# A frequency-domain convolution: TensorE adds up the complex product inside the inverse transform, and real and imaginary parts share one instruction

## The chip, the core and the metric

The kernel runs on one core of one Trainium2 chip. The metric is the device time of one execution in microseconds (us). Three runs of the kernel before took 1038.53, 1036.26 and 1037.77 us; the median is 1037.77 us. PE is TensorE, PEld its weight load, DVE is VectorE, ACT is ScalarE, POOL is GpSimd, SP issues transfers.

## The reference

The program is a decoder of two layers on an input of 2 x 1024 tokens of width 256. What the change touches is the first mixer of layer 0, a Hyena convolution. Projections and a short convolution give three sequences x0, x1, v of 1024 tokens. A filter h of two orders is drawn by a small network and scaled by a decay. Then, for each of two orders, the running sequence is convolved with h along the tokens and multiplied by x0 (or x1):

```
v = conv(v, h[0]) * x0      # order 0
v = conv(v, h[1]) * x1      # order 1
out = v @ w_out.T + b_out
```

The convolution is done by transforms: with V and H the spectra of v and h, Y = V * H for complex numbers, that is

```
Yre = Vre * Hre - Vim * Him
Yim = Vre * Him + Vim * Hre
```

and an inverse transform of Y. After it stand a layer norm, a cross attention, a slot mixer, a second attention, a second cross attention and a mixture of experts; none of them is edited.

## The kernel before

All data are 32-bit floats. The 1024 tokens are cut into 8 blocks of 128, and a vector operation works on a tile of 128 partitions x 512 (two batches of 256). The transform has 8 classes of frequencies, worked on in 4 pairs, in the order (0,7), (3,4), (1,6), (2,5). A pair goes through these steps:

1. `even_sums` (POOL, L438 and L439) makes the sums of the even blocks, `sum_odds` (DVE, L461) those of the odd blocks; `split` (DVE, L473 to L484) adds and subtracts the two, real and imaginary parts apart. `mix_evens` and `start_evens` run once ahead of four pairs.
2. `forward` (PE, L774 to L777) makes the spectrum of each class: a complex product with the transform FW, four matmuls of 128x128 by 128x512, two for the real part and two for the imaginary part, into two banks of PSUM.
3. For the filter, `keep` (ACT, L819) copies the spectra to HS. For the signal, `multiply` (DVE, L921) makes the four real products of V and H, four instructions for a class, into the tile T; T holds one pair, so `multiply` of the next pair waits until the inverse transform has read this one, class by class.
4. `join` (POOL, L868 and L869) subtracts and adds those products: two instructions for a class.
5. `inverse` (PE, again L774 to L777, with IV) does four matmuls for a class; `hold` (ACT, L827) copies the result to Z.
6. `sum_pair` (POOL, L876) and `sum_too` (DVE, L931) add and subtract the two classes of a pair into Q; after two pairs `combine` (L756) does the same across pairs into G; `start_sums` (ACT), `gather` (DVE, L940 and L947) and four additions on POOL (L903) make the eight blocks of the result, and `update` (DVE, L954; POOL, L906) multiplies them by x0 or x1.

Each engine runs its own list in the order in which the code is written, and semaphores hold it where it needs another engine. PE's list for an order is: forward of pair 0, forward 1, inverse 0, forward 2, inverse 1, forward 3, inverse 2, inverse 3. DVE's list is: mix_evens, split 0, split 1, multiply 0, split 2, multiply 1, split 3, multiply 2, sum_too 1, combine, multiply 3, sum_too 2, gather, sum_too 3, combine, gather, update. The convolution has two orders one after the other; the filter's four pairs run ahead of them.

## Time and profile before

| what | us |
|---|---|
| median of three runs | 1037.77 |
| the profiled execution | 1035.01 |
| its span, first to last instruction | 1033.2 |
| filter transforms and the start of order 0 | 99.0 to 136.0 |
| order 0: PE's first forward matmul to the end of its last inverse | 136.01 to 204.18 |
| order 0: sums, gathering and update after it | 204.18 to 234.10 |
| order 1: start | 234.10 to 247.05 |
| order 1: PE's first forward matmul to the end of its last inverse | 247.05 to 314.72 |
| order 1: the rest, and the change of stage | 314.72 to 344 |

A forward or inverse class is four matmuls; each has two records in the trace, so a line of the code with 16 classes has 32 records. The ends of matmuls are modelled (a record of 0.59 us overlaps the next), so paces are read from the distance between starts. The view by stretches gives the mean granted clock of TensorE as a share of its upper level, 2.4 GHz; 0.50 is the lower level, 1.2 GHz.

### The profile page before, as it was taken

How to read it: one execution, taken by the hardware profiler on the slowest of the kernel's cores; microseconds unless marked ns; L12 is line 12 of the kernel's file. 1: busy time of each engine (PE TensorE's matmuls, PEld its weight loads, DVE VectorE, ACT ScalarE, POOL GpSimd, SP SyncE). 2: the span in 40 equal slices, each digit the busy share in tenths (PEclk: the TensorE clock that was granted, in tenths of full speed). 3: DMA queues.
4: the chain of work that ended last, by engine and by line, in shares of the span. 5: the costliest groups of instructions: out<-in, count | busy, mean ns of one | idle time of the engine just before them, and what ended most of it. 6: DMA issues, size and time to landing. Idle time of an engine off the chain costs nothing. (4 is left out here: it accounts for less than half of the span.)

```text
span 1033.2 us, 13200 instructions
## 1 busy us (share of the span) xinstructions
PE 815.9 (79%) x3469; PEld 564.2 (55%) x3469; DVE 685.9 (66%) x1572; ACT 421.4 (41%) x986; POOL 424.5 (41%) x352
## 2 busy tenths in 40 slices
PE   7795977805971786866885788999989999999982
PEld 2343333302430564644453666478878888888851
DVE  4887598999899757656598766556324433335666
ACT  5463401311031354523202335146646666666653
POOL 0630446464757400030055310567737710017774
PEclk9898989956996899888997987999999999999996
DMA  7000000000020133100599165258858855568865
GB/s 268 1 1 15 1 0 0 1 0 0 0 82 0 31 93 89 43 0 1 193 410 408 62 274 253 77 184 246 266 183 248 260 163 161 163 175 266 263 185 155
DMA packets 88959, 134.89 MB, mean 131 GB/s; under 512 B 14104, under 2 KB 72280, under 8 KB 87610
## 3 DMA queue, kind: packets, MB, share of 16 engines
q1 hardware_dynamic: 51938, 83.66, 24.5%
q0 software_dynamic: 9216, 25.18, 7.8%
q10 hardware_dynamic: 27736, 25.22, 7.1%
q8 instruction: 33, 0.54, 0.2%
q14 instruction: 36, 0.29, 0.1%
HBM read 68.87 MB, written 65.14 MB: 130 GB/s over the span
## 5 line engine op out<-in xcount | busy, mean ns | idle before, releaser
L2121 PE MATMUL PS<-EW,ex_xgT 128*128 x756 | 195.7, 382 | 0.6 <-ACT ex_xgT L2187 0.6
L2358 DVE TENSOR_TENSOR IV<-IV,PS 128x128 f32<-128x128 f32 x189 | 54.4, 288 | 145.2 <-ACT IV L2193 142.4
L2121 PEld LDWEIGHTS PS<-EW,ex_xgT 128*128 128x128 f32 x756 | 129.5, 191 | 11.2 <-issue 1.3
L1983 POOL DMA_INDIRECT sorted<-X,ex_row x96 | 98.0, 1021 | 82.5 <-DVE ex_row L2281 53.9
L2134 PE MATMUL PS<-EW,IV 128*128 x378 | 112.8, 381 | 0.2 <-DVE IV L2364 0.2
L2187 ACT ACTIVATE ex_xgT<-PS 128x256 f32<-128x256 f32 x189 | 72.3, 383 | 90.4 <-ACT zeros L2199 83.0
L1991 POOL DMA_INDIRECT IV<-outputs,ex_row x64 | 62.6, 978 | 112.5 <-DMA outputs<-zeros 93.6
L2199 ACT ACTIVATE zeros<-PS 128x256 f32<-128x256 f32 x189 | 72.4, 383 | 29.6 <-PE PS L2134 29.1
L2134 PEld LDWEIGHTS PS<-EW,IV 128*128 128x128 f32 x378 | 71.9, 191 | 10.7 <-issue 1.0
L2106 PE MATMUL PS<-ident,ex_xg 128*128 128x128 f32 x378 | 72.3, 274 | 4.5 <-DMA ex_xg<-sorted 3.9
L2364 DVE COPY IV<-PS 128x128 f32<-128x128 f32 x189 | 54.6, 289 | 24.3 <-PE PS L2128 23.5
L2106 PEld LDWEIGHTS PS<-ident,ex_xg 128*128 128x128 f32 x378 | 53.2, 141 | 23.6 <-DMA ex_xg<-sorted 4.3
L249 PE MATMUL PS<-FW,ident 128*128 128x512 f32 x12 | 11.0, 1074 | 61.6 <-DVE cv_sums L452 34.5
L827 ACT ACTIVATE cv_z<-PS 128x512 f32<-128x512 f32 x32 | 16.9, 599 | 104.7 <-PE PS L777 65.8
L2193 ACT ACTIVATE IV<-PS 128x128 f32<-128x128 f32 x189 | 52.4, 277 | 5.1 <-PE PS L2121 5.1
L2128 PE MATMUL PS<-ident,IV 128*128 128x128 f32 x189 | 51.7, 273 | 0.0
L868 POOL TENSOR_TENSOR cv_t<-cv_t 128x512 f32<-128x512 f32 x16 | 23.6, 1474 | 65.7 <-DVE cv_t L921 65.7
L331 PE MATMUL PS<-ident,X 128*128 128x128 f32 x160 | 25.7, 295 | 28.3 <-DVE X L309 17.9
L567 PE MATMUL PS<-XT,pj_w 128*128 128x512 f32 x96 | 46.4, 640 | 0.0
L667 DVE SCALAR_TENSOR_TENSOR pj_taps<-pj_padded,cols,pj_taps 128x2048 f32<-128x2048 f32 x12 | 40.4, 3370 | 7.1 <-ACT pj_taps L647 6.9
L921 DVE TENSOR_TENSOR cv_t<-PS,cv_hs 128x512 f32<-128x512 f32 x64 | 39.3, 679 | 6.5 <-PE PS L777 6.4
L285 DVE TENSOR_TENSOR X<-PS,X 128x512 f32<-128x512 f32 x40 | 27.2, 680 | 22.3 <-PE PS L1025 6.8
(395 smaller groups left out, 1761.9 us busy)
## 6 DMA issues: line engine op xcount, KB each, us to landing
ex_xg<-sorted SPq DMA_DIRECT2D x189, 128.0 KB
outputs<-zeros ACTq DMA_DIRECT2D x189, 128.0 KB, 2.8
sorted<-zeros SPq DMA_DIRECT2D x2, 6656.0 KB, 40.8
EW<-in_experts SPq DMA_DIRECT2D x8, 1536.0 KB, 21.4
sorted<-zeros SPq DMA_DIRECT2D x1, 11776.0 KB, 48.3
XT<-in_xT SPq DMA_DIRECT2D x4, 512.0 KB, 8.6
X<-in_x SPq DMA_DIRECT2D x4, 512.0 KB, 5.5
out<-X SPq DMA_DIRECT2D x4, 512.0 KB, 3.4
```

The costliest lines, as they stand in the source:

```text
L567: ins = t.matmul(m.PS[:, n % 4, :], W[:, k, c * P:(c + 1) * P], m.XT[:, k, g * BANK:(g + 1) * BANK], start=k == 0, stop=k == KD - 1)
L1983: pool.indirect_dma_start(m.sorted[b][:, :], bass.IndirectOffsetOnAxis(ap=row[:, i, k:k + 1], axis=0), m.X[:, i, :], None).then_inc(spread ...
L1991: pool.indirect_dma_start(yg(n), None, m.outputs[b][:, :], bass.IndirectOffsetOnAxis(ap=row[:, i, k:k + 1], axis=0)).then_inc(fetched[n % ...
L2106: ins = t.transpose(m.PS[:, XB + j % 2, k * P:(k + 1) * P], XG[:, j % RING, k * P:(k + 1) * P], m.ident[:, :])
L2121: ins = t.matmul(m.PS[:, GB + j % 2, 0:D], XGT[:, j % 2, k, :], weights_of(j, k * D), start=k == 0, stop=k == KD - 1)
L2128: t.transpose(m.PS[:, TB + j % 2, 0:P], HG[:, j % 2, :], m.ident[:, :]).then_inc(h_turned, 1)
L2134: t.matmul(m.PS[:, DB + j % 2, 0:D], HGT[:, j % 2, :], weights_of(j, 2 * D), start=True, stop=True).then_inc(downed, 1)
L2187: a.activation(XGT[:, j % 2, :, :], m.PS[:, j % 2, 0:KD * P].rearrange("p (k t) -> p k t", k=KD), ACT.Copy).then_inc(x_ready, 1)
L2193: a.activation(SG[:, j % 2, :], m.PS[:, 2 + j % 2, 0:P], ACT.Silu).then_inc(silued, 1)
L2199: a.activation(Y[:, j % STORES, :], m.PS[:, 6 + j % 2, 0:D], ACT.Copy).then_inc(y_ready, 1)
L2358: v.tensor_tensor(HG[:, j % 2, :], SG[:, j % 2, :], m.PS[:, 2 + j % 2, P:2 * P], ALU.mult).then_inc(h_ready, 1)
L2364: v.tensor_copy(HGT[:, j % 2, :], m.PS[:, 4 + j % 2, 0:P]).then_inc(hT_ready, 1)
```

## The change

POOL's `join` is gone. `multiply` writes the four products with the sign of Vim*Him turned (one wide instruction for both parts times Hre, one for Vre times Him, one for Vim times minus Him), and `inverse` reads all four: for each of the two output banks four matmuls accumulate instead of two, so a class takes eight matmuls. Waits on `joined` become waits on `products`, which a class now raises by three.

The rest puts real and imaginary parts side by side in memory, and where two instructions of 128x512 had the same operation on both parts, one instruction of 128x1024 does both: `even_sums` (two to one), the sums and differences of `split` (four to two, and for even pairs the two ahead of them to one), `sum_pair` and `sum_too` (four to two for a pair), and half of `combine`. To make the operations equal, signs move into the tables of `gather` and into the choice of transform plane in `forward` and `inverse`. `forward` now waits for both halves of `split`.

```diff
 def even_sums(pool, m, cv, n):
...
-    re, im = (cv.U(n)[:, 1, z, :] for z in range(2))
     j = ORDER[n % PAIRS]
-    base, c, s = (cv.PLUS, cv.C0, cv.S0) if j in (0, 3) else (cv.MINUS, cv.C1, cv.S1)
-    pool.tensor_tensor(re, base, c, ALU.add if j < 2 else ALU.subtract).then_inc(cv.evened, 1)
-    pool.tensor_tensor(im, s, cv.W4, ALU.add if j < 2 else ALU.subtract).then_inc(cv.evened, 1)
+    half = 0 if j in (0, 3) else 1
+    pool.tensor_tensor(cv.U(n)[:, 2:4, :], cv.bases[half], cv.turned[half], ALU.add if j < 2 else ALU.subtract).then_inc(cv.evened, 1)
...
 def split(v, m, cv, n):
...
-    one, two = cv.U(n)[:, 0, :, :], cv.U(n)[:, 1, :, :]
-    v.tensor_tensor(one[:, 0, :], two[:, 0, :], cv.ODD[:, 0, :], ALU.add).then_inc(cv.halves, 1)
-    v.tensor_tensor(one[:, 1, :], cv.ODD[:, 1, :], two[:, 1, :], ALU.subtract).then_inc(cv.halves, 1)
-    v.wait_ge(cv.halves, 4 * n + 2)
-    v.tensor_tensor(two[:, 0, :], two[:, 0, :], cv.ODD[:, 0, :], ALU.subtract).then_inc(cv.halves, 1)
-    v.tensor_tensor(two[:, 1, :], cv.ODD[:, 1, :], two[:, 1, :], ALU.add).then_inc(cv.halves, 1)
+    sums, differences = cv.U(n)[:, 0:2, :], cv.U(n)[:, 2:4, :]
+    v.tensor_tensor(sums, differences, cv.ODD[:, :, :], ALU.add).then_inc(cv.halves, 1)
+    v.wait_ge(cv.halves, 2 * n + 1)
+    v.tensor_tensor(differences, differences, cv.ODD[:, :, :], ALU.subtract).then_inc(cv.halves, 1)
...
             for to in which:
-                x, op, y = terms[to]
-                eng.tensor_tensor(G[to], x, y, op).then_inc(combined, 1)
+                op = (ALU.add, ALU.subtract)[to % 2]
+                if to < 2:
+                    eng.tensor_tensor(GS[:, 2 * to:2 * to + 2, :], one[:, 0:2, :], two[:, 0:2, :], op).then_inc(combined, 2)
+                else:
+                    for z in range(2):
+                        eng.tensor_tensor(GS[:, 2 * to + z, :], one[:, 2 + z, :], two[:, 3 - z, :], op).then_inc(combined, 1)
...
                 def inverse(r):
                     for i, c in enumerate(classes(r)):
-                        t.wait_ge(joined, 4 * r + 2 * i + 2)
+                        t.wait_ge(products, 6 * r + 3 * i + 3)
                         if r >= 1:
                             t.wait_ge(held, 4 * r - 2 + 2 * i)
-                        complex_product(4 + 2 * i, IV, c, T[:, i, 0, :], T[:, i, 2, :], 1).then_inc(inverses, 1)
+                        rr, ir, ri, ii = (T[:, i, n, :] for n in range(4))
+                        plus, minus = (1, 2) if i else (2, 1)
+                        for n, (plane, x) in enumerate(((0, rr), (0, ii), (minus, ri), (minus, ir))):
+                            t.matmul(m.PS[:, 4 + 2 * i, :], IV[:, c, plane, :], x, start=n == 0, stop=n == 3)
+                        for n, (plane, x) in enumerate(((0, ri), (0, ir), (plus, rr), (plus, ii))):
+                            ins = t.matmul(m.PS[:, 5 + 2 * i, :], IV[:, c, plane, :], x, start=n == 0, stop=n == 3)
+                        ins.then_inc(inverses, 1)
...
-                    join(r)
                     even_sums(pool, m, cv, n + 2)
-                    join(r + 1)
                     even_sums(pool, m, cv, n + 3)
                     sum_pair(r)
-                    join(r + 2)
-                    join(r + 3)
-                    sum_pair(r + 2, (0, 2))
-                    sum_pair(r + 3, (0, 2))
-                    combine(pool, 2 * o + 1, (6, 7))
+                    sum_pair(r + 2, (0,))
+                    sum_pair(r + 3, (0,))
+                    combine(pool, 2 * o + 1, (3,))
...
-                        h = [HS[:, c, z, o * D:(o + 1) * D].unsqueeze(1).to_broadcast([P, B, D]) for z in range(2)]
-                        for to, (vz, hz) in enumerate(((0, 0), (1, 1), (0, 1), (1, 0))):
-                            v.tensor_tensor(T[:, i, to, :].rearrange("p (b n) -> p b n", b=B),
-                                            m.PS[:, 2 * i + vz, :].rearrange("p (b n) -> p b n", b=B),
-                                            h[hz], ALU.mult).then_inc(products, 1)
+                        v.tensor_tensor(both(T[:, i, 0:2, :]), both(m.PS[:, 2 * i:2 * i + 2, :]),
+                                        re.to_broadcast([P, 2 * B, D]), ALU.mult).then_inc(products, 1)
+                        v.tensor_tensor(one(T[:, i, 2, :]), one(m.PS[:, 2 * i, :]), im.to_broadcast([P, B, D]),
+                                        ALU.mult).then_inc(products, 1)
+                        v.scalar_tensor_tensor(one(T[:, i, 3, :]), one(m.PS[:, 2 * i + 1, :]), -1.0, im.to_broadcast([P, B, D]),
+                                               ALU.mult, ALU.mult).then_inc(products, 1)
```

On PE, before, order 0: the last forward class ahead of the first inverse (it reads the tile X) and the two classes of that inverse (they read T, named cv_t):

```order
L774 MATMUL PS<-X,FW 128x512 [waits cv_products,cv_halves]
L775 MATMUL PS<-X,FW 128x512
L776 MATMUL PS<-X,FW 128x512
L777 MATMUL PS<-X,FW 128x512
L774 MATMUL PS<-cv_t,IV 128x512 [waits cv_joined]
L775 MATMUL PS<-cv_t,IV 128x512
L776 MATMUL PS<-cv_t,IV 128x512
L777 MATMUL PS<-cv_t,IV 128x512
L774 MATMUL PS<-cv_t,IV 128x512 [waits cv_joined]
L775 MATMUL PS<-cv_t,IV 128x512
L776 MATMUL PS<-cv_t,IV 128x512
L777 MATMUL PS<-cv_t,IV 128x512
```

The same place on PE in the changed kernel:

```order
L771 MATMUL PS<-X,FW 128x512 [waits cv_products,cv_halves]
L772 MATMUL PS<-X,FW 128x512
L773 MATMUL PS<-X,FW 128x512
L774 MATMUL PS<-X,FW 128x512
L794 MATMUL PS<-cv_t,IV 128x512 [waits cv_products]
L794 MATMUL PS<-cv_t,IV 128x512 x3
L796 MATMUL PS<-cv_t,IV 128x512 x4
L794 MATMUL PS<-cv_t,IV 128x512 [waits cv_products]
L794 MATMUL PS<-cv_t,IV 128x512 x3
L796 MATMUL PS<-cv_t,IV 128x512 x4
```

An inverse class has eight matmuls in place of four and waits for DVE's products in place of POOL's joins; the forward classes and the order of classes stay.

On POOL, before, order 0, from the second class of join 1 to join 2 (cv_t is T, cv_q is Q, cv_z is Z, X holds the halves of split):

```order
L868 TENSOR_TENSOR cv_t<-cv_t 128x512 [waits cv_products]
L869 TENSOR_TENSOR cv_t<-cv_t 128x512
L438 TENSOR_TENSOR X<-cv_sums 128x512 [waits cv_spectra]
L439 TENSOR_TENSOR X<-cv_sums 128x512
L876 TENSOR_TENSOR cv_q<-cv_z 128x512 [waits cv_held]
L876 TENSOR_TENSOR cv_q<-cv_z 128x512 x3
L868 TENSOR_TENSOR cv_t<-cv_t 128x512 [waits cv_products]
L869 TENSOR_TENSOR cv_t<-cv_t 128x512
L868 TENSOR_TENSOR cv_t<-cv_t 128x512 [waits cv_products]
L869 TENSOR_TENSOR cv_t<-cv_t 128x512
```

POOL's whole list for order 0 after start_evens, in the changed kernel:

```order
L438 TENSOR_TENSOR X<-cv_sums 128x1024 x4
L873 TENSOR_TENSOR cv_q<-cv_z 128x1024 x4
L753 TENSOR_TENSOR cv_sums<-cv_q 128x512 x2
L895 TENSOR_TENSOR XT<-XT,cv_t 128x512 x4
L898 TENSOR_TENSOR V<-XT,V 128x512 x2
```

The sixteen joins of an order are gone, and the even sums and pair sums stand in instructions twice as wide, half as many.

## Rows read from the trace of the kernel before

**Rows 1.** The page, part 1: busy us (share of span) and instructions of each engine.

```profile
PE 815.9 (79%) x3469; PEld 564.2 (55%) x3469; DVE 685.9 (66%) x1572; ACT 421.4 (41%) x986; POOL 424.5 (41%) x352
```

**Rows 2.** Stretches of two orders: length, busy us of engines, granted clock, DMA share, GB/s.

```profile
136.01:204.18 68.17, 60.36 (x128) 25.65 (x128) 60.74 (x73) 12.89 (x25) 38.69 (x26) 0.93 0.00 0
204.18:234.10 29.92, 0.16 (x1) 0.00 (x0) 29.78 (x30) 5.79 (x12) 18.50 (x12) 0.55 0.00 0
...
247.05:314.72 67.67, 59.87 (x128) 25.46 (x128) 60.75 (x73) 12.90 (x25) 38.68 (x26) 0.94 0.09 31
```

**Rows 3.** The same view, of the first 16 forward matmuls of each order.

```profile
136.01:151.36 15.35, 15.35 (x33) 6.84 (x34) 14.31 (x20) 2.19 (x4) 6.61 (x5) 0.90 0.00 0
...
247.05:263.19 16.14, 16.14 (x32) 7.09 (x33) 14.30 (x20) 2.19 (x4) 6.59 (x5) 0.86 0.00 0
```

**Rows 4.** Groups by line, PE, 122 to 344 us: records, busy, mean ns, idle before.

```profile
L777 PE MATMUL PS<-cv_t,IV 128*128 128x512 f32 x32 | 16.3, 592 | 0.0
```

**Rows 5.** Timeline, PE and its weight load, order 0: start, length, instruction, idle before.

```profile
151.36 1.02 PE L774 MATMUL PS<-cv_t,IV 128*128 128x512 f32 x2
151.36 0.19 PEld L774 LDWEIGHTS PS<-cv_t,IV 128*128 128x128 f32 x1 [0.24 <-issue]
...
160.26 1.10 PE L774 MATMUL PS<-X,FW 128*128 128x512 f32 x2 [1.87 <-DVE cv_t L921]
...
177.82 2.05 PE L774 MATMUL PS<-X,FW 128*128 128x512 f32 x2 [3.59 <-DVE cv_t L921]
...
196.37 1.12 PE L774 MATMUL PS<-cv_t,IV 128*128 128x512 f32 x2 [1.78 <-POOL cv_t L869]
...
200.64 1.12 PE L774 MATMUL PS<-cv_t,IV 128*128 128x512 f32 x2 [0.57 <-POOL cv_t L869]
...
203.32 1.02 PE L777 MATMUL PS<-cv_t,IV 128*128 128x512 f32 x2
```

**Rows 6.** Timeline, DVE, filter stage and order 0.

```profile
88.96 4.73 DVE L667 SCALAR_TENSOR_TENSOR pj_taps<-pj_padded,cols,pj_taps 128x2048 f32<-128x2048 f32 x2
...
101.27 2.50 DVE L461 SCALAR_TENSOR_TENSOR cv_sums<-X,cv_sums 128x512 f32<-128x512 f32 x4 [4.17 <-ACT cv_sums L416]
...
133.33 1.29 DVE L473 TENSOR_TENSOR cv_odd<-cv_sums 128x512 f32<-128x512 f32 x2
...
144.69 2.48 DVE L921 TENSOR_TENSOR cv_t<-PS,cv_hs 128x512 f32<-128x512 f32 x4 [0.88 <-PE PS L777]
...
147.09 5.70 DVE L461 SCALAR_TENSOR_TENSOR cv_sums<-V,cv_sums 128x512 f32<-128x512 f32 x4
...
168.59 1.67 DVE L480 TENSOR_TENSOR X<-X,cv_odd 128x512 f32<-128x512 f32 x1 [3.68 <-POOL X L439]
...
179.99 4.75 DVE L931 TENSOR_TENSOR cv_q<-cv_z 128x512 f32<-128x512 f32 x4
...
199.38 8.59 DVE L947 SCALAR_TENSOR_TENSOR XT<-cv_sums,XT 128x512 f32<-128x512 f32 x7
...
210.28 5.83 DVE L756 TENSOR_TENSOR cv_sums<-cv_q 128x512 f32<-128x512 f32 x6
```

**Rows 7.** Timeline, POOL and ACT, order 0.

```profile
145.12 1.27 POOL L869 TENSOR_TENSOR cv_t<-cv_t 128x512 f32<-128x512 f32 x1
...
148.86 1.71 POOL L869 TENSOR_TENSOR cv_t<-cv_t 128x512 f32<-128x512 f32 x1
...
191.19 1.08 ACT L827 ACTIVATE cv_z<-PS 128x512 f32<-128x512 f32 x2 [14.30 <-PE PS L777]
...
204.02 2.07 ACT L827 ACTIVATE cv_z<-PS 128x512 f32<-128x512 f32 x4 [4.17 <-POOL cv_q L876]
```

**Rows 8.** Groups by line and shape, POOL, whole span.

```profile
L1002 POOL TENSOR_TENSOR X<-X,ho_bias 128x512 f32<-128x512 f32 x8 | 9.9, 1277 | 6.8 <-POOLq L760 6.8
...
L1438 POOL TENSOR_TENSOR X<-X,su_bo 128x4096 f32<-128x4096 f32 x1 | 8.8, 8844 | 0.0
```

**Rows 9.** Waits from 344 us on: who waited for whom, us, times, longest.

```profile
POOL X L1002 <- POOLq L760: 6.8, 1, 6.8
```

More of the change, by code:

```diff
@@ L736, in hyena_convolve @@
         order_step = sem("order_step")
-        kept, products, joined, inverses, held, sums, combined, started, scaled, pool_added, added, pool_updated = (
-            sem(n) for n in ("kept", "products", "joined", "inverses", "held", "sums", "combined", "started", "scaled",
+        kept, products, inverses, held, sums, combined, started, scaled, pool_added, added, pool_updated = (
+            sem(n) for n in ("kept", "products", "inverses", "held", "sums", "combined", "started", "scaled",
                              "pool_added", "added", "pool_updated"))
         def combine(eng, k, which):
-            eng.wait_ge(sums, 8 * (k + 1))
+            eng.wait_ge(sums, 4 * (k + 1))
             if k:
@@ L780, in forward @@
                     for i, c in enumerate(classes(n)):
-                        t.wait_ge(halves, 4 * n + 2 * i + 2)
+                        t.wait_ge(halves, 2 * n + 2)
                         if 0 < n <= PAIRS:
@@ L799, in _ @@
                     if o:
-                        t.wait_ge(products, 8 * PAIRS * o)
+                        t.wait_ge(products, 6 * PAIRS * o)
                         t.wait_ge(cv.mixed, 4 * (o + 1) + 4)
@@ L807, in _ @@
                             inverse(PAIRS * o + s - 1)
-                t.wait_ge(products, 8 * PAIRS * ORDERS)
+                t.wait_ge(products, 6 * PAIRS * ORDERS)
                 t.wait_ge(added, PER_ORDER * ORDERS)
@@ L824, in hold @@
                         if r >= 1 and i == 0:
-                            a.wait_ge(sums, 4 * r)
+                            a.wait_ge(sums, 2 * r)
                         for z in range(2):
@@ L862, in _, with sum_pair @@
                 cv.own = Steps(pool, order_step)
-                def join(r):
-                    for i in range(2):
-                        pool.wait_ge(products, 8 * r + 4 * i + 4)
-                        pool.tensor_tensor(T[:, i, 0, :], T[:, i, 0, :], T[:, i, 1, :], ALU.subtract).then_inc(joined, 1)
-                        pool.tensor_tensor(T[:, i, 2, :], T[:, i, 2, :], T[:, i, 3, :], ALU.add).then_inc(joined, 1)
-                def sum_pair(r, which=(0, 1, 2, 3)):
+                def sum_pair(r, which=(0, 1)):
                     pool.wait_ge(held, 4 * (r + 1))
@@ L918, in multiply @@
                             v.wait_ge(inverses, 2 * r - 1 + i)
-                        h = [HS[:, c, z, o * D:(o + 1) * D].unsqueeze(1).to_broadcast([P, B, D]) for z in range(2)]
-                        for to, (vz, hz) in enumerate(((0, 0), (1, 1), (0, 1), (1, 0))):
-                            v.tensor_tensor(T[:, i, to, :].rearrange("p (b n) -> p b n", b=B),
-                                            m.PS[:, 2 * i + vz, :].rearrange("p (b n) -> p b n", b=B),
-                                            h[hz], ALU.mult).then_inc(products, 1)
+                        re, im = (HS[:, c, z, o * D:(o + 1) * D].unsqueeze(1) for z in range(2))
+                        both = lambda x: x.rearrange("p r (b n) -> p (r b) n", b=B)
+                        one = lambda x: x.rearrange("p (b n) -> p b n", b=B)
+                        v.tensor_tensor(both(T[:, i, 0:2, :]), both(m.PS[:, 2 * i:2 * i + 2, :]),
[4 more added lines that the diff above has]
+                                               ALU.mult, ALU.mult).then_inc(products, 1)
                 def sum_too(r, which):
@@ L930, in sum_too @@
                     for to in which:
-                        v.tensor_tensor(Q[:, r % 2, to, :], Z[:, 0, to // 2, :], Z[:, 1, to // 2, :],
-                                        SUM_OPS[to]).then_inc(sums, 1)
+                        v.tensor_tensor(Q[:, r % 2, 2 * to:2 * to + 2, :], Z[:, 0, :, :], Z[:, 1, :, :], SUM_OPS[to]).then_inc(sums, 1)
                 def gather(k):
@@ L970, in _ @@
                     r = PAIRS * o
-                    sum_too(r + 1, (0, 1, 2, 3))
-                    combine(v, 2 * o, range(8))
+                    sum_too(r + 1, (0, 1))
+                    combine(v, 2 * o, range(4))
                     multiply(r + 3)
-                    sum_too(r + 2, (1, 3))
+                    sum_too(r + 2, (1,))
                     gather(2 * o)
-                    sum_too(r + 3, (1, 3))
-                    combine(v, 2 * o + 1, range(6))
+                    sum_too(r + 3, (1,))
+                    combine(v, 2 * o + 1, range(3))
                     gather(2 * o + 1)
```

54 lines of the change are left out of this document (26 added, 28 removed).

## The prediction

> **What bounds the kernel now.** I read the page's busy shares first: PE leads with 79%, DVE has 66%, POOL 41% [rows 1]. Those are means over a decoder of many stages and say nothing about this one, so the next view is the one by stretches, cut at the convolution. The reader is to see three things in it. In the two long stretches (136.01 to 204.18, 247.05 to 314.72) PE is busy for 60.4 of 68.2 us and DVE for 60.7: neither is full, and neither has much to give [rows 2]. In the stretch after each, PE has nothing and DVE is full: 29.8 of 29.9 us [rows 2]. And POOL, 38.7 us busy in a long stretch, is never full.
>
> The timeline of PE says who waits for whom. PE stands still before a forward pair because `multiply` on DVE has not emptied the bank (1.87 and 3.59 us), and before an inverse because `join` on POOL is not done (1.78 and 0.57) [rows 5]. DVE in turn is stretched by POOL: four `sum_odds` take 2.50 us with POOL idle and 5.70 beside it, and it waits 3.68 us for POOL's even sums, which stand behind joins in POOL's queue [rows 6]. So before the change the order is a loop over DVE, POOL and PE in which DVE and POOL set the pace and PE has about 13 us of slack per order: its 64 matmuls at full pace need 54.9 us of the 68.2. The pace: a weight load of 0.19 us and 0.24 us until the next are one pass, 0.43 us; a matmul is two passes, 0.86 us; a class of four 3.43 us [rows 5].
>
> **The change, part by part.**
>
> *PE.* An inverse class has eight matmuls instead of four. All 16 inverse classes are on PE's list with the same shape as now, and none of the 32 records of the inverse line that is listed has idle time before it; they show 592 ns each, the modelled length of a pass at full pace [rows 4]. So 64 more matmuls at 0.86 us, 27.5 us per order, 55 in all. An order's list becomes 32 forward and 64 inverse matmuls, 96 x 0.858 = 82.4 us. To this comes the slow start: the first 16 forward matmuls need 13.7 us at full pace and took 15.35 and 16.14 [rows 3], 1.6 and 2.4 us more, at a mean granted clock of 0.90 and 0.86. PE is as idle before them as now, so I keep both. PE's chain is then 84.0 and 84.8 us, if it never waits.
>
> *Does PE wait?* Follow order 0. Inverse 0 class 0 runs for 6.87 us and frees its half of T; `multiply` 1 class 0 follows on DVE, then waits for class 1, because T has one pair. That class ends 6.87 us later; DVE needs about 0.3 us to see it and 2.4 us for the products (2.48 before [rows 6]; now three instructions, one twice as wide). Meanwhile PE does forward 2 class 0, 3.43 us, which needs only products that ended 4 us ago. So products of class 1 are ready some 0.7 us before forward 2 class 1 asks for them. The next inverse has its data too. The same holds for each later pair; before inverse 3 class 1 a whole inverse class covers the products. The cover is thin (0.7 us, twice per order): if `multiply` took 3.5 us, PE would lose under 1 us each time. `split` of the next pair follows `multiply` on DVE and has over 13 us until PE wants it. The even sums no longer stand behind joins. DVE has about 4 us of idle time in each pair, so sums and the first `combine` are hidden as well. PE never waits, and DVE and POOL no longer set anything in this stretch.
>
> The growth: 84.0 against 68.17 is +15.9 us in order 0; 84.8 against 67.67 is +17.2 in order 1 [rows 2, 3].
>
> *Start of an order.* `forward` now waits for both halves. Before, PE starts 2.7 us after `split` does (133.33 [rows 6] to 136.01 [rows 2]). Now three wide instructions stand ahead. A wide one: two of 128x2048 take 4.73 us, four of 512 take 2.50 [rows 6], or 1.09 ns per further element, so 1024 take about 1.15 us between starts. Three and two semaphore hops of 0.1 make 3.65: +0.95 us per order. The scramble of `mix_evens` and `sum_odds` with POOL ahead of it does the same work on the same port, so I leave its end at 133.33; +-1 us.
>
> *After the last inverse.* Before, `hold` had to copy both classes after PE's end (2.07 us), because Z was still held by older sums [rows 7]; now class 0 is copied during class 1 and only 1.08 us is left (the price of one class [rows 7]). Then `sum_too` 3 and `sum_pair` 3, one wide instruction each. For POOL 512 elements take 1.277 us and 4096 take 8.84 [rows 8], 2.11 ns per further element, so 1024 take 2.36 us; with DVE's 1.15 that is 3.5 if they exclude each other, 2.4 if they don't. Before, the combine on DVE began at 210.28 [rows 6], 4.2 us after `hold` ended. I take 3.5. The gather of the first half, 8.59 us long [rows 6] and before in the way of these sums, is done while inverse 3 runs. `combine` itself: two wide, two narrow on DVE and two on POOL, as much port time as its 5.83 us now. Gather and update behind it are the same instructions. Together -1.0 -0.7 and a margin of 0.2 for the starts: -1.5 us per order.
>
> The Trainium skill, page "SBUF — State Buffer", section "Who interferes with whom", states that VectorE with two SBUF inputs and GpSimd reading SBUF take turns on one port pair, each for its whole instruction. The trace agrees: POOL's 1.27 us become 1.71 beside such a DVE instruction, DVE's 2.50 become 5.70, and `multiply`, which has one input in PSUM, stays at 2.48 with POOL busy beside it [rows 6, 7]. By the rule the last sums are the 3.5 us taken; without it they are 2.4 and an order ends 1.1 us earlier. It speaks against the wide POOL instructions, which keep DVE off twice as long at a meeting; the sum of both queues does not change by that.
>
> *Filter stage.* Two splits stand in DVE's full queue before 99 us, each some 0.15 us shorter: -0.3 us. After it PE's filter transforms run back to back and hide the rest. No DMA is issued or moved; behind the convolution the next stage begins at a barrier (POOL's first instruction there waits for it, 6.8 us [rows 9]), so a later end is passed on in full.
>
> *Sum.* Order 0: 0.95 + 15.9 - 1.5 = 15.3. Order 1: 0.95 + 17.2 - 1.5 = 16.6. With -0.3: +31.6 us. The profiled execution took 1035.01 us (span 1033.2), so 1066.6; the median of the runs is 2.8 us higher, which would be 1069.4. I say **1068 us**.
>
> **Rivals.**
>
> *DVE and POOL stay the bound, and the kernel gets faster.* What speaks for it is what the joins cost DVE now: per order 3.2 us on `sum_odds` (5.70 for 2.50), about 2.2 on the two steps behind them, 3.7 of waiting for even sums, 2.35 on `sum_too` 1 (4.75 for 2.4), 1.1 on `sum_too` 2 and 3.2 on the first of the seven gathers [rows 6]: about 16 us per order, 32 in all, and 1006 us. It needs PE to hide the extra matmuls. PE's chain exceeds that of DVE by 31 us per order (15 lost, 16 not gained); over 64 inverse matmuls that is 0.49 each, so it decides where an inverse matmul costs under about 0.37 us. One could hope so because pairs of matmuls now use the same plane of IV. Against it: the weight load is busy for 0.19 of each 0.43 us pass and sits idle for the rest [rows 5], so it isn't what sets the pace. Chance 0.05.
>
> *Partly hidden.* PE's chain as above, but the head or the tail gives more: a PE that starts at full clock (-4 us in all), sums that don't exclude each other (-2), a gather less crowded by POOL (up to -3 per order). 1056 to 1062 us. Chance 0.10.
>
> *The clock goes the other way.* If the lower level, at half the pace, held for the whole of the first two forward pairs of an order, as in stretches at 0.50 now, an order would grow by another 11 to 12 us: 1080 to 1092. Against it: PE reached 0.94 and 0.93 in stretches with pauses [rows 2], and now it has none. Chance 0.05.
>
> *The change doesn't do what it says*, so that an inverse still waits for POOL: its list has no join left, so I give it nothing.
>
> **How the numbers follow.** The forecast, a PE chain without waits, has 0.80 and its own range 1062 to 1074 (+-1 us at each start and tail, the 2.8 us between profile and median). The stated range takes in most of the partly hidden case: 1055 to 1076. What a measurement of this kernel can tell from no change is about 0.2%, 2 us. Faster has the 0.05 of the first rival, slower 0.94 from the other cases, and 0.01 is left for a balance of the two.
>
> **What would show it.** Right: PE from the first forward matmul to the last inverse takes 84 to 85 us in each order with no idle gap over 1 us, granted clock about 0.97; `multiply` waits for the inverse in PE's name, 4 us at a time; POOL's busy time falls by some 45 us; `sum_odds` of pairs 2 and 3 take 2.5 us; the tail from the last inverse to the end of the update is 28 to 29 us. Wrong: matmuls of the inverse closer together than 0.8 us, a PE that waits for products for more than 2 us, or an order that ends with DVE full and PE done early.

## The result and the profile after

The changed kernel takes 1069.29 us (median of 4 runs, 1063.88 to 1073.39) against 1037.01 of the kernel before: ratio 1.0311, 95% interval 1.0247 to 1.0374. It is slower by 32.3 us, and its time is 1.3 us above the forecast. The profiled execution took 1073.39 us (span 1071.6), 38.4 more than the profiled one of before.

The page's busy line of the changed kernel [rows 1 for before]:

```profile
PE 866.9 (81%) x3597; PEld 589.1 (55%) x3597; DVE 659.9 (62%) x1510; ACT 422.2 (39%) x986; POOL 365.9 (34%) x300
```

PE has 51 us more, POOL 58.6 and DVE 26 less: work has left two engines and the third has become the path. The view by stretches, cut at the first forward matmul of an order, the end of its last inverse, and the start of the next order's even terms (for order 1, the end of the convolution). Columns as in [rows 2]:

```profile
139.06:224.10 85.04, 85.04 (x192) 37.34 (x192) 51.37 (x55) 13.94 (x26) 12.54 (x5) 0.97 0.00 0
224.10:252.64 28.54, 0.16 (x1) 0.00 (x0) 24.84 (x22) 4.97 (x9) 18.97 (x11) 0.59 0.00 0
266.80:351.12 84.32, 84.32 (x192) 37.09 (x192) 51.36 (x55) 13.94 (x26) 12.54 (x5) 0.98 0.08 25
351.12:379.23 28.11, 3.96 (x6) 1.26 (x6) 23.78 (x22) 3.27 (x6) 16.82 (x10) 0.58 0.00 0
```

In both long stretches PE is busy for all of the 85.04 and 84.32 us, at a granted clock of 0.97 and 0.98; before it was 60.4 of 68.2 [rows 2]. DVE falls from 60.7 to 51.4 and now waits. The timeline of PE in order 0 (start, length, instruction, idle time before it) shows how the 85 us are made:

```profile
139.06 2.08 PE L771 MATMUL PS<-X,FW 128*128 128x512 f32 x2 [10.27 <-DVE X L480]
140.93 1.91 PE L772 MATMUL PS<-X,FW 128*128 128x512 f32 x2
142.64 1.79 PE L773 MATMUL PS<-X,FW 128*128 128x512 f32 x2
144.27 1.02 PE L774 MATMUL PS<-X,FW 128*128 128x512 f32 x2
...
155.43 3.60 PE L794 MATMUL PS<-cv_t,IV 128*128 128x512 f32 x8
158.86 3.60 PE L796 MATMUL PS<-cv_t,IV 128*128 128x512 f32 x8
162.29 3.60 PE L794 MATMUL PS<-cv_t,IV 128*128 128x512 f32 x8
```

One idle gap, ahead of the first matmul; three matmuls at about half pace; from then on one every 0.86 us, and an inverse class in two pieces of 3.43 us. The 1.78 and 3.59 us that PE lost on products and joins [rows 5] are gone. The other side of it, on VectorE and then on GpSimd:

```profile
151.10 2.49 DVE L460 SCALAR_TENSOR_TENSOR cv_sums<-V,cv_sums 128x512 f32<-128x512 f32 x4
...
169.43 1.22 DVE L914 TENSOR_TENSOR cv_t<-PS,cv_hs 128x1024 f32<-128x1024 f32 x1 [4.45 <-PE PS L796]
...
171.77 4.42 DVE L474 TENSOR_TENSOR cv_odd<-cv_sums 128x512 f32<-128x512 f32 x2
...
225.41 1.23 DVE L927 TENSOR_TENSOR cv_q<-cv_z 128x1024 f32<-128x1024 f32 x1 [6.01 <-ACT cv_z L831]
228.92 4.53 DVE L750 TENSOR_TENSOR cv_sums<-cv_q 128x1024 f32<-128x1024 f32 x2 [2.29 <-POOL cv_q L873]
```

```profile
170.52 5.12 POOL L873 TENSOR_TENSOR cv_q<-cv_z 128x1024 f32<-128x1024 f32 x2 [12.15 <-ACT cv_z L831]
...
225.46 3.38 POOL L873 TENSOR_TENSOR cv_q<-cv_z 128x1024 f32<-128x1024 f32 x1 [11.36 <-ACT cv_z L831]
```

`sum_odds` takes 2.49 us where the joins made it 5.70 [rows 6], and `multiply` waits 4.45 us for the inverse: VectorE got its time back and has no use for it. Where a wide GpSimd instruction runs, VectorE still stands: two instructions of 0.69 us take 4.42.

One landmark serves all comparisons below, the first instruction behind the convolution's barrier, on GpSimd. Its start is called the end of the convolution. In the changed kernel:

```profile
379.23 6.18 POOL L997 TENSOR_TENSOR X<-X,ho_bias 128x512 f32<-128x512 f32 x5 [6.75 <-POOLq L757]
```

Before it stands at 344.20: the convolution has grown by 35.03 us. What lies behind is unedited, and took 689.0 us before and 692.4 after. The table has the ends of the convolution, from one profile for each row, and the times of all kernels. e3_half_inverse leaves out half of the products in each inverse, so its output is not the convolution:

| kernel | matmuls of an inverse class | end of convolution, us | median, us | ratio to before (95%) |
|---|---|---|---|---|
| before | 4 | 344.20 | 1036.94 to 1037.88 | |
| after | 8 | 379.23 | 1069.29 | 1.0311 (1.0247 to 1.0374) |
| e1_pe_join_narrow | 8 | 373.47 | 1057.79 | 1.0219 (1.0172 to 1.0265) |
| e2_wide_only | 4 | 345.19 | 1043.25 | 1.0054 (1.0036 to 1.0071) |
| e3_half_inverse | 4 | 325.45 | 1022.12 | 0.9846 (0.9827 to 0.9864) |
| e4_six_matmuls | 6 | 351.61 | 1043.17 | 1.0052 (1.0035 to 1.0070) |
| e5_warm_after | 8 | 371.16 | 1061.95 | 1.0239 (1.0209 to 1.0268) |
| e6_warm_before | 4 | 340.79 | 1028.08 | 0.9905 (0.9890 to 0.9920) |
| e7_pure_delay | 4 | 378.54 | 1063.86 | 1.0247 (1.0223 to 1.0271) |
| e8_after_again | 8 | 378.85 | 1074.36 | 1.0352 (1.0333 to 1.0370) |
| e9_wide_dve_warm | 4 | 331.57 | 1023.36 | 0.9853 (0.9829 to 0.9876) |
| e10_wide_warm | 4 | 338.23 | 1029.05 | 0.9927 (0.9912 to 0.9941) |
| e11_wide_dve | 4 | 336.15 | 1032.26 | 0.9945 (0.9920 to 0.9970) |
| e12_before_again | 4 | 344.77 | 1037.18 | 0.9993 (0.9983 to 1.0004) |

### The profile page after: what moved, and what is told of

The parts are those of the page before. It is cut to its first block and busy times, and to the rows that moved or that the text cites. A ratio compares the mean times of both kernels' runs of the same rounds, so it can differ in the third digit from the quotient of the medians.

```text
span 1071.6 us, 13345 instructions
## 1 busy us (share of the span) xinstructions
PE 866.9 (81%) x3597; PEld 589.1 (55%) x3597; DVE 659.9 (62%) x1510; ACT 422.2 (39%) x986; POOL 365.9 (34%) x300
## 5 line engine op out<-in xcount | busy, mean ns | idle before, releaser
L873 POOL TENSOR_TENSOR cv_q<-cv_z 128x1024 f32<-128x1024 f32 x8 | 21.7, 2728 | 119.2 <-ACT cv_z L831 119.2
L794 PE MATMUL PS<-cv_t,IV 128*128 128x512 f32 x128 | 57.5, 592 | 0.0
L796 PE MATMUL PS<-cv_t,IV 128*128 128x512 f32 x128 | 57.5, 592 | 0.0
L914 DVE TENSOR_TENSOR cv_t<-PS,cv_hs 128x1024 f32<-128x1024 f32 x16 | 19.6, 1225 | 56.4 <-PE PS L796 50.2
L331 PE MATMUL PS<-ident,X 128*128 128x128 f32 x160 | 25.3, 291 | 30.9 <-DVE X L309 19.4
```

The lines of the kernel that those rows point to most:

```text
L794: t.matmul(m.PS[:, 4 + 2 * i, :], IV[:, c, plane, :], x, start=n == 0, stop=n == 3)
L796: ins = t.matmul(m.PS[:, 5 + 2 * i, :], IV[:, c, plane, :], x, start=n == 0, stop=n == 3)
```

## The experiments

**What does the join in PE cost by itself, and what the wide instructions?** Two kernels do one part each. The first is the kernel before without the join and with the eight matmuls, everything else narrow:

```diff
-                        t.wait_ge(joined, 4 * r + 2 * i + 2)
-                        complex_product(4 + 2 * i, IV, c, T[:, i, 0, :], T[:, i, 2, :], 1).then_inc(inverses, 1)
+                        t.wait_ge(products, 8 * r + 4 * i + 4)
+                        for n, (plane, x) in enumerate(((0, rr), (0, ii), (2, ri), (2, ir))):
+                            t.matmul(m.PS[:, 4 + 2 * i, :], IV[:, c, plane, :], x, start=n == 0, stop=n == 3)
...
```

> The kernel before with one part of the change alone: no join on POOL, eight matmuls for an inverse class, all vector instructions left at 128x512. Theory (TensorE's chain of 96 matmuls per order, 82.4 us, sets the time and nothing else of the change matters much): PE runs without a gap from the first forward to the last inverse, 84 to 85 us per order, the start of an order is 1.1 us earlier than in the changed kernel because forward waits for one half only, the tail 0 to 1 us longer; 1066 us, within 4 us of the changed kernel. Rival (a good part of the loss comes from the wide instructions, which keep VectorE off the shared port for twice as long): 1050 us or less.

Measured: 1057.79 us, end of the convolution at 373.47, +29.3 us. PE has no gap here either (83.95 and 84.33 us for an order). The expectation of 1066 missed. The convolution ends 5.8 us ahead of that of the changed kernel (379.23 - 373.47). Of these, 2.2 us were expected: each order starts 1.1 us sooner after `split`. The others are 2.5 us ahead of order 0 and 1.1 us on its first matmuls. They are not the price of the wide instructions alone, because here the filter transforms began at full pace (1.10 us for the first pair, the two records of one matmul, against 2.04 in the changed kernel). The larger part of the missed median lies in the unedited stages, which took 682.3 us in this profile and 692.4 in that of the changed kernel.

The second is the changed kernel with the join back on GpSimd, as one wide instruction, and four matmuls:

```diff
-                        t.wait_ge(products, 6 * r + 3 * i + 3)
...
+                        t.wait_ge(joined, 2 * r + i + 1)
+                        complex_product(4 + 2 * i, IV, c, T[:, i, 0, :], T[:, i, 1, :], 1 if i else -1).then_inc(inverses, 1)
...
+                        pool.tensor_tensor(T[:, i, 0:2, :], T[:, i, 0:2, :], T[:, i, 2:4, :], ALU.add).then_inc(joined, 1)
```

> The changed kernel with the join back on POOL (one instruction of 128x1024 for a class) and four matmuls for an inverse class; the wide instructions stay. Theory: the loss is TensorE's, so it is all gone; PE waits again for joins and products, 67 to 69 us from first forward to last inverse, VectorE a few us less busy; 1036 us, between 1031 and 1041. Rival (wide POOL instructions hold VectorE's two-input instructions off for longer and cost more than they save): 1045 us or more.

Measured: 1043.25 us, end at 345.19. It lies between theory and rival: halving the number of instructions on VectorE and GpSimd gains nothing here. The end moved by +1.0 us against before, and by +0.4 against e12_before_again, whose filter transforms began as slowly as those of this kernel (2.04 us).

**Is it PE's list alone?** Then fewer matmuls must give back their full time, down to where something else ends last. The first kernel leaves out two of the four products in each inverse (ii and ir are not accumulated; no join, four matmuls). The second lets GpSimd add ri and ir only, so that six matmuls remain:

```diff
-                        for n, (plane, x) in enumerate(((0, rr), (0, ii), (minus, ri), (minus, ir))):
+                        for n, (plane, x) in enumerate(((0, rr), (minus, ri))):
...
```

```diff
+                        for n, (plane, x) in enumerate(((0, rr), (0, ii), (minus, ir))):
...
+                        pool.tensor_tensor(T[:, i, 1, :], T[:, i, 1, :], T[:, i, 2, :], ALU.add).then_inc(joined, 1)
```

> The changed kernel with four matmuls for an inverse class and no join anywhere: the inverse leaves out two of the four products (Vim*Hre and Vim*Him), which are still computed. Theory: this is the changed kernel without its price; PE's chain is 64 matmuls, 55 us, plus 2 us of slow start, still without waits, 57 to 58 us per order against 68 before; start 1.1 us later, tail about as before; 1016 us, between 1011 and 1022. Rival (VectorE and POOL would set the pace as soon as PE's extra matmuls are gone, and the joins cost them little): 1030 us or more. A third view, that the joins cost VectorE 16 us per order: 1006 us.

> The changed kernel with the imaginary part joined on POOL (one instruction of 128x512 for a class) and the real part accumulated by TensorE: six matmuls for an inverse class. Theory (each matmul on PE's chain costs its 0.86 us): 16 matmuls fewer per order, -13.7 us, and about 1 us of waiting for the last join, so 71 to 73 us per order from first forward to last inverse and 1043 us, between 1038 and 1048. Rival (a step, not a slope: once POOL is back in the loop the time is that of the kernel before or worse than it by the join's latency at every pair): PE with waits of over 2 us at each pair and 1050 us or more.

Measured: ends at 325.45 and 351.61. Eight to six matmuls gives 27.6 us, eight to four 53.8; 32 and 64 matmuls at 0.858 us are 27.5 and 54.9. The times, 1022.12 and 1043.17, fit the theory: the second is what it gave, the first lies 0.1 us above the upper edge. The two long stretches of e3_half_inverse and one instruction of VectorE's timeline, then the same of e4_six_matmuls:

```profile
139.01:196.63 57.62, 57.62 (x128) 25.18 (x128) 49.13 (x52) 13.82 (x26) 12.53 (x5) 0.96 0.00 0
240.00:296.60 56.60, 56.60 (x128) 24.88 (x128) 49.12 (x52) 13.82 (x26) 12.53 (x5) 0.97 0.12 37
```

```profile
176.26 1.23 DVE L914 TENSOR_TENSOR cv_t<-PS,cv_hs 128x1024 f32<-128x1024 f32 x1 [1.01 <-PE PS L796]
```

```profile
139.17:210.30 71.13, 71.13 (x160) 31.21 (x160) 56.84 (x54) 13.94 (x26) 26.54 (x13) 0.97 0.00 0
252.98:323.55 70.57, 70.57 (x160) 30.92 (x160) 56.86 (x54) 13.94 (x26) 26.55 (x13) 0.97 0.09 30
```

```profile
165.91 1.23 DVE L924 TENSOR_TENSOR cv_t<-PS,cv_hs 128x1024 f32<-128x1024 f32 x1 [2.73 <-PE PS L796]
```

PE is busy for the whole of each stretch, and even at four matmuls VectorE waits for it, 1.01 us. So PE sets the pace at four, six and eight; at six GpSimd still makes one join of 128x512 for a class, and PE never waits for it. And e2 against e3, equal but for the join (and the products left out), and both with slow filter transforms, shows what the join on GpSimd costs as one wide instruction for a class: 19.7 us. The narrow joins of the kernel before were not taken out by themselves at four matmuls. This is the gain that the change reaches for; it pays 64 matmuls, 55 us, for it.

**The clock where PE comes out of a pause.** The next kernel is the changed one with unread matmuls, which only keep PE busy, ahead of the filter transforms and both orders:

```diff
+                        t.wait_ge(biased, GROUPS * C)
+                        warm_up(t, m, 0, m.XT[:, 0, 0:BANK], 7)
...
+                t.wait_ge(kept, 4 * PAIRS - 2)
+                warm_up(t, m, 0, m.XT[:, 0, 0:BANK], 10)
...
-                        warm_up(t, m, 0, m.FW[:, 0:2, 0:2, :])
+                        warm_up(t, m, 0, m.FW[:, 0:2, 0:2, :], 4)
```

> Changed kernel, with matmuls that nobody reads put in where the trace of the changed kernel shows TensorE coming out of a pause at the lower clock: 7 ahead of the last transposes before the filter transforms, 10 ahead of order 0, 4 in place of 2 ahead of order 1. Theory (the missed +1.9 us of the filter stage and the slow first matmuls of both orders are the clock after a pause, and nothing else): the filter's forward transforms go back to about 1.0 us from the first on (-1.9 us), the slow start of order 0 goes (-2.6 us) and that of order 1 becomes less (-1 to -2 us): convolution ends 5 to 6 us earlier than in the changed kernel, at 373 to 374 us; the stages behind vary by 10 us with the run, so the median only within 1058 to 1070 us. Rival (the wider operations of VectorE and GpSimd delay these transforms through their inputs, the clock is a side effect): the convolution ends within 1.5 us of the changed kernel's 379.2 us.

Measured: end at 371.16, -8.1 us, more than the 5 to 6 expected. PE in this kernel:

```profile
97.34 1.10 PE L774 MATMUL PS<-cv_t,FW 128*128 128x512 f32 x2 [1.20 <-PEq L520]
...
135.33 1.12 PE L774 MATMUL PS<-X,FW 128*128 128x512 f32 x2 [1.71 <-DVE X L480]
136.29 1.02 PE L775 MATMUL PS<-X,FW 128*128 128x512 f32 x2
```

Order 0 starts 3.7 us earlier, where 1.9 were expected: the filter transforms run at full pace, and so do the transposes ahead of them. It then loses nothing on its first matmuls: the first 16 take 13.84 us at a granted clock of 1.00, where the changed kernel took 16.37 at 0.84. The rest, 1.8 us, lies in order 1. The same edit on the kernel before:

> Kernel before, with the same unread matmuls put in. It has no slow filter transforms to lose; the slow starts of its two orders are 1.6 and 2.4 us. Theory (the start of an order is paid on TensorE's chain): the convolution ends 2 to 4 us earlier than the 344.2 us of before, so faster than before by 0.2 to 0.4% if the stages behind stay as they are: 1034 us (1030 to 1039). Rival (the chain of before is paced by the turn through the join and not by TensorE alone, a slow start is caught up): convolution end within 1 us of 344.2, time 1037 us.

Measured: end at 340.79, -3.4 us, inside the range given, though only a part of it comes about as the theory says. Order 0 begins 2.2 us earlier, mostly because the last transposes ahead of the filter transforms run at full pace too (2.04 us for 3.65), which the expectation had not counted. From its first matmul to its last, order 0 then takes 2.1 us less: a slow start is paid there as well, though PE has pauses later. In order 1 the first pair still took 1.84 us, and the order got 0.9 us longer. The median, 1028.08 us, is 9.8 below before and below the range given; the profiled execution took 1031.32, 3.7 less than that of before, so, as far as one profile tells, most of the rest is not in the convolution.

**Is the lost time passed on?** The kernel before, with 30 memsets ahead of the last combine of order 1:

```diff
+                        for n in range(30):
+                            if n:
+                                v.wait_ge(delayed, n)
+                            v.memset(cv.ODD[:, :, :], 0.0).then_inc(delayed, 1)
```

> Kernel before, with 30 memsets of 128x1024 on VectorE, one after the other, ahead of the last combine of order 1: some 32 to 36 us of nothing at the end of the convolution, with all of the work as before. Theory (what the convolution loses is passed on to the end in full, by the stages behind, except for their own spread with the granted clock of up to 10 us): the convolution ends later by 32 to 36 us, and the whole kernel by 25 to 40 us: 1062 to 1078 us. Rival (a part of the delay is hidden behind the convolution, by transfers or work that later stages wait for): the whole kernel loses less than 20 us, below 1057 us.

Measured: end at 378.54, +34.3 us; the whole kernel +26.0 in the median, +30.9 between the profiled executions. The delay is passed on, less 3 to 8 us, and the next run tells where such a difference lies.

> The changed kernel a second time, for its times and for a second profile. Theory (of its executions some end near 1064 and some near 1073 us, and they differ in the unedited stages behind the convolution, by the clock that TensorE is granted there): the convolution ends within 1 us of 379.2 us whatever the time, and a profile near 1064 us has its 9 us in the stages behind. Rival (the two times come from the convolution): a profile near 1064 us has the convolution end at 370 to 372 us.

Measured: six times, one at 1063.45 and five from 1071.61 to 1075.04, median 1074.36; the profile fell on 1063.45. Its convolution ends at 378.85, 0.38 us from the first profile. The rest of the 9.9 us is in the stages behind. Two of these stages of the first profile, one line each, then the same two of the second:

```profile
534.24:635.41 101.17, 80.26 (x283) 51.04 (x284) 75.30 (x147) 20.94 (x46) 37.52 (x34) 0.87 0.70 274
635.41:687.81 52.40, 41.83 (x236) 32.37 (x235) 33.73 (x132) 20.80 (x42) 3.00 (x4) 0.90 0.64 260
```

```profile
532.36:629.48 97.12, 77.53 (x285) 49.34 (x286) 75.03 (x147) 20.98 (x46) 37.57 (x34) 0.89 0.74 285
629.48:678.49 49.01, 40.16 (x235) 31.39 (x234) 33.80 (x132) 20.67 (x42) 3.00 (x3) 0.93 0.68 278
```

The same instructions, the same work on VectorE to 0.3 us, but PE needs 4.4 us less and the granted clock is higher (0.89 and 0.93 for 0.87 and 0.90). One group of it, the same 12 matmuls, in the first profile and in the second:

```profile
L2028 PE MATMUL PS<-XT,EW 128*128 128x512 f32 x12 | 8.0, 822 | 1.0 <-PEq L1099 1.0
```

```profile
L2028 PE MATMUL PS<-XT,EW 128*128 128x512 f32 x12 | 5.7, 607 | 1.0 <-PEq L1099 1.0
```

So unedited stages behind the same convolution differ by 9.5 us between two executions of one program. That is why the ends of the convolution, and not the medians alone, carry the argument here.

**Which of the wide instructions cost?** GpSimd's or VectorE's. Join on GpSimd, four matmuls, warm starts; the first kernel splits GpSimd's instructions into 128x512 again, the second keeps them wide:

```diff
-    pool.tensor_tensor(cv.U(n)[:, 2:4, :], cv.bases[half], cv.turned[half], ALU.add if j < 2 else ALU.subtract).then_inc(cv.evened, 1)
+    for z in range(2):
+        pool.tensor_tensor(cv.U(n)[:, 2 + z, :], cv.bases[half][:, z, :], cv.turned[half][:, z, :],
+                           ALU.add if j < 2 else ALU.subtract).then_inc(cv.evened, 1)
...
```

> Join back on GpSimd (four matmuls to an inverse), the pairs in one instruction on VectorE alone, GpSimd in single ones of 128x512, and the unread matmuls ahead of the filter transforms and of both orders. Theory (the wide operations pay on VectorE, 1.22 us for 2 x 0.69, and cost on GpSimd, behind which VectorE's instructions stretch; the warm start is worth 3.4 us in the kernel before): the convolution ends at 336 to 340 us, before e6's 340.8 and before the same kernel with wide operations on GpSimd; time 1022 to 1032 us. Rival (wide operations buy nothing off the path, as the one that joins in the turn is what counts): convolution end at 340 to 342 us, as in e6.

> The kernel e2_wide_only (join on GpSimd as one operation of 128x1024, all other pairs in one instruction too) with the unread matmuls. Theory (e2's convolution end of 345.2 holds about 2 us of slow filter transforms and some 2 to 4 us of slow starts of the orders): convolution end at 338 to 342 us, time 1024 to 1035 us, and up to 3 us later than the kernel with GpSimd's operations single. Rival (a join in one operation of 2.4 us is late in each turn, and that is what e2 pays): convolution end at 343 us or later.

Measured: ends at 331.57 and 338.23. GpSimd's width alone costs 6.7 us, twice the 3 that I allowed for; the first kernel is better than its theory, 9.2 us before e6, the second at the lower edge of its own. The 6.7 us are spread: 1.2 ahead of order 0, 2.1 and 1.6 in the two long stretches, 1.8 behind them. At 1023.36 us, 0.9853 of before, e9 beats both kernels. With everything wide (e10) the convolution still ends 2.6 us before e6; but there order 1 began at full pace (1.13 us for the first pair) and in e6 it did not (1.84), so the wide form is not shown to be the cause. Two groups by line of VectorE, the gather and the split's sum, of e9_wide_dve_warm, then of e10_wide_warm (there the lines are L478 and L951):

```profile
L955 DVE SCALAR_TENSOR_TENSOR XT<-cv_sums,XT 128x512 f32<-128x512 f32 x24 | 27.6, 1214 | 0.0
...
L480 DVE TENSOR_TENSOR X<-X,cv_odd 128x1024 f32<-128x1024 f32 x7 | 10.5, 1503 | 7.5 <-POOL X L439 7.3
```

```profile
L951 DVE SCALAR_TENSOR_TENSOR XT<-cv_sums,XT 128x512 f32<-128x512 f32 x24 | 32.0, 1397 | 0.0
...
L478 DVE TENSOR_TENSOR X<-X,cv_odd 128x1024 f32<-128x1024 f32 x7 | 12.7, 1812 | 4.8 <-POOL X L438 4.6
```

The same 24 gathers take 4.4 us more beside wide GpSimd instructions. That VectorE's held instructions are the whole of the 6.7 us is argued and not shown. Without the warm starts:

> The kernel e9_wide_dve_warm without the unread matmuls: join back on GpSimd, pairs in one instruction on VectorE alone. Theory (the wide instructions pay on VectorE and cost on GpSimd): the convolution ends 4 to 8 us later than e9's 331.6, at 336 to 340 us, thus still 4 to 8 us before the kernel before; with slow filter transforms (first pair of matmuls over 1.9 us). Rival (e9's gain is the warm start): convolution end at 343 us or later.

Measured: end at 336.15, 4.6 us after e9 and 8.0 before the kernel before. Theory held for the end; the slow filter transforms that I also expected were not there (first pair 1.10 us).

**Is the filter's clock the change's doing?** All wide kernels without unread matmuls ahead of them had shown slow filter transforms, and before had not; but the pure delay, which is the kernel before up to there, showed them too.

> The kernel before, profiled once more, for its filter transforms. If their clock is chance, as the run with the pure delay suggests (the same program up to there, first pair of matmuls 2.04 us where before has 1.10), the first pair may show either 1.1 or 2.0 us; if 2.0, the split of pair 4 begins 0.5 to 2.5 us later than at 133.33 us and the convolution ends 0.5 to 2.5 us after 344.2. If before shows 1.10 again and an end within 0.5 us of 344.2, the clock there goes with the program and not with the execution.

Measured: the same program, now with 2.04 us. PE's last transposes and first filter transforms in before, in e12_before_again, in the changed kernel, and in e11_wide_dve:

```profile
94.44 3.65 PE L581 MATMUL PS<-ident,pj_taps 128*128 128x128 f32 x16 [6.24 <-DVE V L675]
99.23 1.10 PE L774 MATMUL PS<-cv_t,FW 128*128 128x512 f32 x2 [1.14 <-PEq L524]
```

```profile
92.95 3.65 PE L581 MATMUL PS<-ident,pj_taps 128*128 128x128 f32 x16 [7.67 <-DVE V L675]
97.75 2.04 PE L774 MATMUL PS<-cv_t,FW 128*128 128x512 f32 x2 [1.14 <-PEq L524]
99.58 1.92 PE L775 MATMUL PS<-cv_t,FW 128*128 128x512 f32 x2
```

```profile
94.19 3.65 PE L577 MATMUL PS<-ident,pj_taps 128*128 128x128 f32 x16 [7.53 <-DVE V L671]
98.98 2.04 PE L771 MATMUL PS<-cv_t,FW 128*128 128x512 f32 x2 [1.14 <-PEq L520]
```

```profile
93.55 3.64 PE L579 MATMUL PS<-ident,pj_taps 128*128 128x128 f32 x16 [7.53 <-DVE V L673]
98.34 1.10 PE L773 MATMUL PS<-cv_t,FW 128*128 128x512 f32 x2 [1.15 <-PEq L522]
```

The same program shows both, so the clock there can differ from one execution to the next. In before_again the slow transforms came after a start 1.5 us earlier, so that the convolution ended only 0.57 us later. So the slow clock does not need the wide instructions. Whether wide instructions on GpSimd make it more frequent stays open: with them, and without unread matmuls, it was slow in all five profiles (the changed kernel twice, e2, e3, e4); without them in two of five (e7 and e12, but not before, e1 and e11).

## Why the prediction was right or wrong

The direction and the mechanism held; one term had the wrong sign, and two were mis-sized. The convolution grew by 35.0 us instead of 31.6; 2.2 of these 3.4 us are the filter stage's.

*PE's chain* (predicted 84.0 and 84.8 us, no waits): 85.04 and 84.32, no gap. The growth is 16.9 and 16.65 us for 15.9 and 17.2. The slow start, taken over as 1.6 us in order 0, was 2.6: three matmuls at about half pace where before it was nearly two. The reason given for keeping it, that PE is as idle before them as now, did not hold there: PE stood for 10.27 us ahead of order 0, and for 9.07 before. In the four profiles with 9.1 us ahead of it (before, e1, e7, e12) the third matmul ran at full pace, in the six with 10.2 to 10.3 (the changed kernel twice, e2, e3, e4, e11) it did not. In order 1 it was 1.9 for 2.4. In e5 the same matmuls on the same inputs run at full pace from the first on, so it is the clock. The price of a matmul, 0.858 us, is confirmed by e3 and e4. Of the 13 us of slack that the prediction saw in PE's order, 7.8 were waits (1.87, 3.59, 1.78 and 0.57 [rows 5]); the other 5.5 were nearly all matmuls at the lower pace, after the start and after the wait of 3.59 us.

*Does PE wait?* It never does; the thin cover of 0.7 us was there and was enough (in the first turn of order 0 the products end at 171.85 us, and the forward class that needs the bank begins at 172.59). The wide product takes 1.22 us, the three of them 2.4, as predicted.

*Start of an order* (predicted +0.95 us each): +1.11 and +1.13. Before, PE began 2.68 us after `split`; now 139.06 - 135.27 = 3.79. A wide instruction takes 1.26 us from start to start there, not the 1.15 reckoned from 128x2048; those two rows in fact give 1.13 ns for each further element, not 1.09, and so 1.20 us.

*After the last inverse* (predicted -1.5 us each): -1.38 and -1.37. Copies, sums and combine follow as worked out: both engines' sums begin at 225.4 and GpSimd's ends 3.4 us later, though alone it takes 2.35. The Trainium skill, page "SBUF — State Buffer", section "Who interferes with whom", has the rule that a VectorE instruction with two SBUF inputs and a GpSimd instruction that reads SBUF keep each other out. The trace agrees with it to 0.1 us (3.5 predicted).

*Filter stage* (predicted -0.3 us): this step failed. The first `split` of order 0 began at 135.27 instead of 133.33, +1.94. I counted the shorter instructions and not whom the wide ones keep waiting. GpSimd (first line) and VectorE (second) in the timeline of the kernel before, then in that of the changed one:

```profile
62.93 1.72 POOL L438 TENSOR_TENSOR cv_t<-cv_sums 128x512 f32<-128x512 f32 x1 [17.51 <-DVE cv_sums L449]
...
63.43 1.77 DVE L452 SCALAR_TENSOR_TENSOR cv_sums<-X,cv_sums 128x512 f32<-128x512 f32 x1
```

```profile
61.69 5.55 POOL L438 TENSOR_TENSOR cv_t<-cv_sums 128x1024 f32<-128x1024 f32 x2 [17.03 <-DVE cv_sums L448]
...
62.19 2.85 DVE L451 SCALAR_TENSOR_TENSOR cv_sums<-X,cv_sums 128x512 f32<-128x512 f32 x1
```

An instruction of 0.69 us is held for 2.85 instead of 1.77: +1.08 us in VectorE's full queue, and 0.1 is gained back behind it. In e9 and e11, with GpSimd narrow, it is 1.77 and 1.76 again. Ahead of order 0 the same instruction is held as long (2.83 us for 1.75), but there `sum_odds` behind it takes 4.63 us instead of 5.68, so the delay is gained back and the prediction's rule, that the sum of both queues does not change, holds; in the filter stage it does not. So the change's own part is +1.0 us. To see it apart from the clock, take the time from the start of VectorE's `pj_taps` at 54 to 56 us to the `split`: 77.68 us in before, 79.84 in e12_before_again, which has the same slow transforms and its `split` at 134.02, and 80.86 in the changed kernel. The other 0.9 us is 2.2 more in the filter transforms, which began at the lower clock, and 1.2 less ahead of `pj_taps`. The prediction let the filter transforms hide the rest, and did not count that their own clock can differ.

*Passed on in full:* held within a spread that I had not priced. The unedited stages took from 682 (e1) to 695 us (e3) in the profiles, and 692 and 683 in two of the same program. So 35.0 us in the convolution are 38.4 in the profiled execution and 32.3 in the medians; that the median came within 1.3 us of the forecast is partly such luck. The second set of runs (e8) has its median at 1074.36 us, 6.4 above the forecast.

*GpSimd* (predicted some 45 us less): 58.6 less. The joins alone were 47.4 us (32 instructions); most of the rest is the sums, which take less in wide instructions.

*The rivals:* that the matmuls are hidden needed a price under 0.37 us; it is 0.86. What that rival counted on the other side, some 32 us in both orders lost to joins, was right in kind and too large for what e3 shows: without a join and with four matmuls the convolution ends 18.7 us before that of before. The partly hidden case had no hold: the tails gave 1.4 us each, which was in the sum, and the heads cost more. The clock did not go the other way either: it was 0.97 and 0.98.

## What to carry to other kernels

Moving additions into the accumulation of a matmul costs PE a full matmul for each further operand (0.86 us here); count the matmuls at PE's pace against the time that the removed engine held up the turn, here 55 us against some 20. Two instructions in one help an engine only where nobody is kept out meanwhile: here they paid on VectorE (e9 ends 9.2 us before e6), and on GpSimd they cost 6.7 us and kept an instruction of VectorE waiting twice as long (2.16 us beyond its own 0.69, where a narrow one kept it 1.08). Compare at a landmark right behind the edited code, as stages behind it can vary by more than the edit.

## What was not expected of the hardware

- The same program is granted a different clock in the same place from one execution to the next: in the kernel before the first pair of the filter transforms takes 1.10 or 2.04 us, and unedited stages of the changed kernel differ by 9.5 us between two profiles. What PE did before is alike but for 1.4 us of idle time ahead of the transposes (6.24 and 7.67 us). That idle time alone does not decide it: e11 and the changed kernel both have 7.53 us there, and the pair takes 1.10 us in the one and 2.04 in the other. What decides it wasn't settled.
- Unread matmuls in PE's pauses are worth 3.4 us (e6), 4.6 (e9 against e11), 7.0 (e10 against e2) and 8.1 us (e5) of the convolution. These are single profiles, and they hold the difference just named: e2 and the changed kernel had slow filter transforms, before and e11 had not. Nor did the unread matmuls always bring a full start: the first pair of order 1 took 1.12 us in e5 and 1.13 in e10, but 1.84 in e6 and 2.08 in e9.
- GpSimd's wide addition takes 2.35 us alone and 2.7 on average beside VectorE (mean of 16 joins in e10: 2687 ns), two narrow ones 3.2 (1583 ns each in e9). So the wide form is less work for GpSimd, and the convolution still ends later with it.
